# Another order of work in each step, and x3 summed from the unmoved halves first

**Profile.** One profiled execution on the slowest core, in us unless ns is written; L12 is line 12 of the kernel. 1 busy time (PEld: TensorE's weight loads), 2 busy tenths in 40 slices (PEclk: granted clock), 3 DMA queues, 4 the chain that ended last, 5 costly groups with the idle time before them and its releaser, 6 DMA issues.

```text
span 825.5 us, 14431 instructions
## 1 busy us (share of the span) xinstructions
PE 723.0 (88%) x3608; PEld 579.4 (70%) x3609; DVE 541.4 (66%) x963; ACT 303.7 (37%) x531; POOL 355.5 (43%) x288
## 2 busy tenths in 40 slices
PE   2789798989999899999899998989989898999962
PEld 2567677868777677877677786767768676877752
DVE  8675476666757666666757566675766667576555
ACT  3453343434333343433334343423434242343220
POOL 2244355353535455352535535253544535352342
PEclk9799899999999999999999999999999999999976
DMA  5642424233343513333342413334232323423311
GB/s 165 148 159 82 99 65 97 66 94 81 78 104 79 105 57 82 75 99 88 83 101 69 99 51 83 96 84 100 67 89 74 99 70 84 98 64 79 85 43 26
DMA packets 70638, 71.59 MB, mean 87 GB/s; under 512 B 13228, under 2 KB 58296, under 8 KB 70584
## 3 DMA queue, kind: packets, MB, share of 16 engines
q1 hardware_dynamic: 70584, 71.04, 33.8%
HBM read 62.60 MB, written 8.39 MB: 86 GB/s over the span
## 4 chain that ended last, share of the span: by engine, by line
PE 54%; DVE 25%; issue 8%; ACT 7%; POOL 2%; DMA 2%; SPq 1%; DVEq 0%; ACTq 0%; POOLq 0%
PE bank L486 8%; PE bank L491 8%; PE bank L487 8%; PE bank L660 8%; PE bank L684 4%; DVE x1p L1311 4%; DVE x3lo L1231 3%; ACT x3lo L836 3%; DVE t2p L1205 3%; PE bank L670 2%; DVE x L1305 2%; DVE x L1237 2%; PE bank L692 2%; PE bank L569 2%; PE bank L570 2%
## 5 line engine op out<-in xcount | busy, mean ns | idle before, releaser
L854 ACT ACTIVATE hp<-bank 128x512 fp32r<-128x512 f32 x128 | 76.1, 595 | 100.2 <-PE bank L560 87.4
L1191 DVE SCALAR_TENSOR_TENSOR hp<-bank,hp 128x512 fp32r<-128x512 f32 x128 | 88.0, 688 | 36.1 <-ACT hp L854 34.3
L487 PE MATMUL bank<-x1p,w_wi 128*128 128x512 f32 x256 | 103.4, 404 | 0.0
L486 PE MATMUL bank<-x1p,w_wi 128*128 128x512 f32 x256 | 103.2, 403 | 0.0
L491 PE MATMUL bank<-x1p,w_wi 128*128 128x512 f32 x256 | 103.2, 403 | 0.0
L486 PE MATMUL bank<-hp,w_wo 128*128 128x512 f32 x256 | 101.8, 398 | 0.0
L487 PE MATMUL bank<-hp,w_wo 128*128 128x512 f32 x256 | 101.6, 397 | 0.0
L491 PE MATMUL bank<-hp,w_wo 128*128 128x512 f32 x256 | 101.4, 396 | 0.0
L1490 POOL TENSOR_TENSOR wa<-wa_raw,wa 128x320 fp32r<-128x320 f32 x16 | 14.1, 881 | 182.7 <-ACT wa L836 182.7
L1532 POOL TENSOR_TENSOR y<-y,gains 128x512 f32<-128x512 f32 x31 | 41.0, 1323 | 72.5 <-DMA gains<-in_prof_g 36.8
L660 PE MATMUL bank<-w_sub,x2p 128*128 x496 | 66.2, 287 | 4.0 <-DVE x2p L1217 4.0
(11 more groups left out here) (224 smaller groups left out, 1567.4 us busy)
## 6 DMA issues: line engine op xcount, KB each, us to landing
adds<-in_prof_adds SPq DMA_DIRECT2D x124, 128.0 KB, 2.9
wb_raw<-in_lora_b SPq DMA_DIRECT2D x128, 80.0 KB, 3.3
x_in<-in_xT SPq DMA_DIRECT2D x128, 64.0 KB, 1.9
out_rows<-y SPq DMA_DIRECT2D x128, 64.0 KB, 2.0
sub_bias<-in_sub_b SPq DMA_DIRECT2D x124, 64.0 KB, 2.7
gains<-in_prof_g SPq DMA_DIRECT2D x124, 64.0 KB, 2.5
wa_raw<-in_lora_a SPq DMA_DIRECT2D x32, 80.0 KB, 1.9
x<-in_weights SPq DMA_DIRECT2D x4, 512.0 KB, 4.4
```

The costliest lines, as they stand in the source:

```text
L486: nc.tensor.matmul(bank, w(0), x(0), start=first, stop=False)
L487: nc.tensor.matmul(bank, w(1), x(0), start=False, stop=False)
L854: nc.scalar.activation(hp[:, m % 2, 0, :], h_bank[m % 2][:, :], ACT.Relu).then_inc(h_hi, 1)
L1191: V.scalar_tensor_tensor(out=hp[:, m % 2, 1, :], in0=h_bank[m % 2][:, :], scalar=0.0, in1=f32(hp[:, m % 2, 0, :]), op0=ALU.max, op1=ALU.su ...
```

**Old kernel.**

| | before |
|---|---|
| time, median of 3 | 825.79 us |
| the profiled execution: its own time, its span | 827.29 us, 825.5 us |
| mean granted clock of TensorE | 0.969 of full speed |
| TensorE matmul busy | 723.0 us (88%) |
| VectorE busy | 541.4 us (66%) |
| ScalarE busy | 303.7 us (37%) |
| GpSimd busy | 355.5 us (43%) |
| chain that ended last | PE 54%, DVE 25%, issue 8%, ACT 7% |

**Computes.**

```python
# each line: x = x + f(x); ids pick one matrix per row (128 rows, 64 tokens, D = 256)
t   = einsum('bsd,brd->bsr', x, lora_A[lang]);  x = x + einsum('bsr,bdr->bsd', t, lora_B[lang]) + emb[lang]
h   = x @ wi.T + 2 * ((x @ cwi_a.T) @ cwi_b.T) + expert_lora(x, expert, ewi_a, ewi_b)     # 1024 wide
h   = relu(h)
x   = x + h @ wo.T + 2 * ((h @ cwo_a.T) @ cwo_b.T) + expert_lora(h, expert, ewo_a, ewo_b)
x   = x + einsum('bnh,boh->bno', x, W[expert]) + b[expert]
z   = relu(einsum('bsh,bhk->bsk', x, down_w[profile]) + down_b[profile])                  # 128 wide
y   = x + einsum('bsk,bkh->bsh', z, up_w[profile]) + up_b[profile]
x   = x + (y - mean(y)) * rsqrt(var(y) + 1e-5) * g[profile] + ln_b[profile]
```

**Modification.** TensorE: `hidden`, `outputs`, `t1` and `y_of` are cut into two pieces each, which are placed apart. The last slice's t2 products of the tail's block now stand within `hidden` 0, and its x2 products behind `hidden` 1. In the first half, y begins ahead of x3 of the second half and ends behind it; `outputs` 4 stands ahead of `hidden` 5. In the second half, y begins ahead of `hidden` 7 and ends between the two pieces of t1. ScalarE and VectorE take their pieces in another order too. In `x3_`, VectorE first adds bias and the halves that stay at their partitions, straight from PSUM, and adds the moved halves (`x3lo`) to that in one operation; before, it added the bias to the moved halves and then the two halves of the banks. The matmuls, the tiles and the transfers are the same in number and size. In the preamble and the last tail the cut pieces stand one behind the other as before (those two places are left out here).

```diff
@@ -543,7 +543,7 @@
             def w_of(t, lo, n=P):
                 return lambda part: t[:, part, lo:lo + n]
 
-            def hidden(n, par, m):
+            def hidden_of_x1(n, par, m):
 
                 if m >= 2 or not first_block(n):
                     pe.wait_ge(h_lo, 8 * n + m - 1)
@@ -552,6 +552,10 @@
                     wait_chunk(pe, WI_CHUNKS[m // 4])
                 for k in range(KD):
                     mm3(bank, w_of(w_wi, k * F + m * P), lambda part: x1p[:, par, part, k, :], k == 0, False)
+
+            def hidden_of_t1(n, par, m):
+
+                bank = h_bank[m % 2][:, :]
                 if m == 0:
                     pe.wait_ge(wb_hi, n + 1)
                     pe.wait_ge(wb_lo, n + 1)
@@ -560,6 +564,10 @@
                 nc.tensor.matmul(bank, wb[:, par, m * P:(m + 1) * P], t1p[:, :], start=False,
                                  stop=True).then_inc(h_psum, 1)
 
+            def hidden(n, par, m):
+                hidden_of_x1(n, par, m)
+                hidden_of_t1(n, par, m)
+
             def piece(par, j):
 
                 return wa[:, par, j * P:(j + 1) * P]
@@ -569,7 +577,10 @@
                 nc.tensor.matmul(t2_bank[:, :], piece(par, KD + m), hid(0), start=first, stop=False)
                 return nc.tensor.matmul(t2_bank[:, :], piece(par, KD + m), hid(1), start=False, stop=last)
 
-            def outputs(n, par, m):
+            def hidden_rows(m):
+                return lambda part: hp[:, m % 2, part, :]
+
+            def t2_of(n, par, m):
 
                 if first_block(n) and m in (0, 4):
                     wait_chunk(pe, WO_CHUNKS[m // 4])
@@ -579,13 +590,19 @@
                     pe.wait_ge(t2_masked, n)
                 pe.wait_ge(h_hi, 8 * n + m + 1)
                 pe.wait_ge(h_lo, 8 * n + m + 1)
-                hid = lambda part: hp[:, m % 2, part, :]
-                last = t2_over(par, m, hid, m == 0, m == KF - 1)
+                last = t2_over(par, m, hidden_rows(m), m == 0, m == KF - 1)
                 if m == KF - 1:
                     last.then_inc(t2_psum, 1)
+
+            def x2_of(m):
+
                 for k in range(KD):
-                    last = mm3(x2_bank[k][:, :], w_of(w_wo, m * D + k * P), hid, m == 0, False)
+                    last = mm3(x2_bank[k][:, :], w_of(w_wo, m * D + k * P), hidden_rows(m), m == 0, False)
                 last.then_inc(h_used, 1)
+
+            def outputs(n, par, m):
+                t2_of(n, par, m)
+                x2_of(m)
 
             def t0(blk, par):
                 if first_block(blk):
@@ -607,13 +624,15 @@
                                                 start=part == 0, stop=part == 1)
                     last.then_inc(x1_psum, 1)
 
-            def t1(blk, par):
+            def t1_hi_of_x1(blk, par):
                 pe.wait_ge(x1_full, 2 * blk + 2)
                 pe.wait_ge(x1_hi, blk + 1)
                 pe.wait_ge(wa_hi, blk + 1)
                 pe.wait_ge(wa_lo, blk + 1)
                 for k in range(KD):
                     nc.tensor.matmul(t1_bank[:, :], piece(par, k), x1p[:, par, 0, k, :], start=k == 0, stop=False)
+
+            def t1_lo_of_x1(blk, par):
                 pe.wait_ge(x1_lo, blk + 1)
                 for k in range(KD):
                     last = nc.tensor.matmul(t1_bank[:, :], piece(par, k), x1p[:, par, 1, k, :], start=False,
@@ -699,15 +718,26 @@
                             window(lambda part: zpads[own][:, part, :], r),
                             lambda part: w_up[:, part, bass.ds(ps[r] * D, D)])
 
-                pe.wait_ge(zt_hi, 2 * blk + half + 1)
-                for t in range(PAIRS):
+                def hi(t):
                     for r in (2 * t, 2 * t + 1):
                         mm_hi_rows(*operands(r), r % 2 == 0)
-                    if t == 0:
-                        pe.wait_ge(zt_lo, 2 * blk + half + 1)
+
+                def lo(t):
                     for r in (2 * t, 2 * t + 1):
                         last = mm_lo_rows(*operands(r), r % 2 == 1)
-                last.then_inc(y_psum, 1)
+                    return last
+
+                def begin():
+                    pe.wait_ge(zt_hi, 2 * blk + half + 1)
+                    hi(0)
+
+                def end():
+                    pe.wait_ge(zt_lo, 2 * blk + half + 1)
+                    lo(0)
+                    hi(1)
+                    lo(1).then_inc(y_psum, 1)
+
+                return begin, end
 
             def first_front():
 
...
@@ -728,14 +759,16 @@
                 if not main:
                     first_front()
                     return
-                hidden(n, par, 0)
+                hidden_of_x1(n, par, 0)
+                if tail:
+                    t2_of(blk_t, 1 - par, KF - 1)
+                hidden_of_t1(n, par, 0)
                 if first_block(n):
                     pe.wait_ge(factor_split, 4)
                     common(4)
-                if tail:
-                    outputs(blk_t, 1 - par, KF - 1)
                 hidden(n, par, 1)
                 if tail:
+                    x2_of(KF - 1)
                     x2_cols(blk_t, 1 - par)
                 hidden(n, par, 2)
                 if first_block(n):
@@ -761,10 +794,13 @@
                     zt(blk_t, 0)
                 outputs(n, par, 3)
                 if tail:
-                    y_of(blk_t, 0, ps)
+                    begin, end = y_of(blk_t, 0, ps)
+                    begin()
+                    pe.wait_ge(zt_biased, 2 * blk_t + 1)
                     x3_of(blk_t, 1, es)
+                    end()
+                outputs(n, par, 4)
                 hidden(n, par, 5)
-                outputs(n, par, 4)
                 if tail:
                     pe.wait_ge(y_rows, 2 * blk_t + 1)
                     x3t(blk_t, 1)
@@ -780,11 +816,16 @@
                     zt(blk_t, 1)
                 if front:
                     x1_cols(blk_f)
+                if tail:
+                    begin, end = y_of(blk_t, 1, ps)
+                    begin()
                 hidden(n, par, 7)
-                if tail:
-                    y_of(blk_t, 1, ps)
                 if front:
-                    t1(blk_f, 1 - par)
+                    t1_hi_of_x1(blk_f, 1 - par)
+                if tail:
+                    end()
+                if front:
+                    t1_lo_of_x1(blk_f, 1 - par)
                     outputs(n, par, 6)
 
             def last_outputs(blk, par):
...
@@ -967,10 +1010,10 @@
                 h(n, 1)
                 if tail:
                     x2(blk_t, 1 - par, 0)
+                h(n, 2)
                 if front:
                     act.wait_ge(h_psum, 8 * n)
                     x_hi(blk_f, 1 - par)
-                h(n, 2)
                 if tail:
                     x3_lo(blk_t, 0)
                 h(n, 3)
@@ -978,25 +1021,26 @@
                     x3t(blk_t, 0)
                     x2(blk_t, 1 - par, 1)
                     z_(blk_t, 0)
+                    zt(blk_t, 0)
                 h(n, 4)
                 if first_block(n):
                     late(4)
                 if tail:
-                    zt(blk_t, 0)
                     x3_lo(blk_t, 1)
+                if front:
+                    lora_hi(blk_f, 1 - par)
+                if tail:
+                    x3t(blk_t, 1)
                 h(n, 5)
                 if first_block(n):
                     late(5)
                 if front:
-                    lora_hi(blk_f, 1 - par)
-                if tail:
-                    x3t(blk_t, 1)
-                if front:
                     act.wait_ge(x1_psum, 2 * blk_f)
                     t0(blk_f)
+                if tail:
+                    z_(blk_t, 1)
                 h(n, 6)
                 if tail:
-                    z_(blk_t, 1)
                     zt(blk_t, 1)
                 if front:
                     x1_hi_of(blk_f, 1 - par)
@@ -1198,9 +1242,11 @@
                 return V.tensor_tensor(dst.rearrange("p (r c) -> p r c", c=SEQ),
                                        bank[:, :].rearrange("p (r c) -> p r c", c=SEQ), m, ALU.mult)
 
-            def t2(blk):
+            def t2_mask(blk):
                 dve.wait_ge(t2_psum, blk + 1)
                 masked(t2f[:, :], t2_bank, 1, blk).then_inc(t2_masked, 1)
+
+            def t2lo(blk):
                 dve.wait_ge(t2_hi, blk + 1)
                 V.tensor_tensor(t2p[LO, :], t2f[LO, :], f32(t2p[LO, :]), ALU.subtract).then_inc(t2_lo, 1)
 
@@ -1225,16 +1271,16 @@
                     dve.wait_ge(landed, 16 * HR * (2 * blk + half + 1))
 
             def x3_(blk, half, own=0, bank_of=x3_bank):
+                dve.wait_ge(x3_psum, 2 * blk + half + 1)
+                wait_tables(blk, half, own, bias_landed)
+                dve.wait_ge(out_rows, 2 * blk)
+                bias = bias_of[own].rearrange("p t c -> p (t c)")
+                even, odd = bank_of[half]
+                V.tensor_tensor(x3[0:SEQ, half, :], even[0:SEQ, :], bias[0:SEQ], ALU.add)
```

(65 more changed lines are left out.)

**Effect.** New time over old: 0.9575, so faster.

The changed kernel takes 790.99 us (790.33 to 791.72); beside it the kernel before took 825.79 us (825.31 to 827.67). The ratio is 0.9575, 95% interval 0.9558 to 0.9592: 34.8 us less.

The account below looks back on a forecast made before the run. TensorE, stopped only by waits for VectorE, was taken as the bound; 1.4 + 0.8 + 0.2 - 0.1 = 2.3 us a step, 32 us over 14 steps, plus about 1 us in the last tail, gave 793 us, 781 to 810 us (8 in 10).

Parts of the forecast that it names:

- TensorE bounds the steady steps and only its waits can shrink: TensorE in the steady steps: no matmul is removed, only waits of 1.4, 1.2 and 0.8 us a step can shrink.
- The t2 wait, 1.4 us a step back: TensorE's wait for t2's low part: earlier t2 products and an earlier mask give back nearly all of 1.4 us a step.
- the danger (830 us): VectorE's new order, hidden 7 behind y, statistics and t1, costs t2 and outputs 2.5 us a step; slower: chance 0.04.
- The x3 wait, 0.8 us a step back: TensorE's wait for x3: the 1.50 us bias addition leaves the chain behind ScalarE's move, and the wait of 0.8 us vanishes.
- The x1 wait, "stays for the most part, 0.2 us back": TensorE's wait for x1's low part, 1.2 us a step: VectorE's chain keeps its order, so only 0.2 us returns.
- 0.1 us lost at outputs 5: TensorE's outputs 5: VectorE's later low part of hidden 5 may cost some 0.1 us a step.
- The 1 us forecast for the last tail: The last tail, behind the steady steps: x3's new sum saves about 1 us there.

**Why the prediction was right, and where its steps were off.**

The time forecast was 793 us, between 781 and 810 us, and 790.99 us was measured. The main cause is the one that was argued: in each step TensorE stopped for two results of VectorE, and the change makes both ready before TensorE comes to them, but for at most 0.06 us. One is x3, which is x with the experts' matrix product and bias added; the other is the low part of t2, the low-rank product of the hidden layer, which VectorE first masks and then splits. TensorE waited 11.4 us for x3 and 19.4 us for t2 over 14 steps; those waits are gone, and a step fell from 47.5 to 44.9 us. The runs show what does it. x3's new sum alone, put into the kernel before, brought the time from 826.6 to 805.9 us. With two changes of VectorE's order added (the mask of t2 first, and at the end of the step y ahead of the low part of hidden 7, the last of the eight slices of the hidden layer) it was 796.7 us, and the whole change makes 791.0 us. With x3's sum taken out of the changed kernel it took 24.8 us more.

- **"TensorE bounds the steady steps and only its waits can shrink": right.** Its busy time stayed (723.0 and 720.4 us), its waits in the 14 steps fell by 33.6 us, the time by 34.8 us.
- **The t2 wait, 1.4 us a step back: right in size, half right in its reason.** The forecast named the mask going ahead of the low part of hidden 0, and t2's products starting a matmul earlier with one more matmul behind them. The first is needed: with the mask put back, a wait of 13.5 us returned and the kernel took 813.7 us. The second is not: with these products in their old place it took 791.5 us. Two things the forecast did not name. The order at the end of the step is needed too: y, its statistics and their aggregation now go ahead of the low part of hidden 7. With VectorE's old end of the step the kernel took 806.1 us: normalize, which needs GpSimd's deviation and stands in front of the mask, then stood 1.10 us for it, and t2's low part ran beside GpSimd (1.36 us in the mean, 0.74 us in the kernel after). That reordering was listed as the danger (830 us); it was a part of the gain. And nearly half of the old wait was the low part's own length: it took 1.32 us in the mean of the 14 steps and 0.68 us where GpSimd's multiplication by the gains had not started ahead of it, which makes, as an estimate, 8.9 of the 19.4 us. In the kernel after it took 0.68 or 0.69 us in 13 of the 14 steps.
- **The x3 wait, 0.8 us a step back: the mechanism was right, the term too small.** The forecast was that unmoved halves and bias are added while ScalarE moves the others. The wait itself was 0.8 us, but x3's new sum alone took 1.5 us off each step (47.47 to 45.92 us). Two things were left out. It cut the t2 wait by 5.5 us, 0.4 us a step: t2's low part ran beside GpSimd's multiplication less often, its mean fell from 1.32 to 0.93 us, and 14 times that difference is the 5.5 us. And a stop costs more than its row of idle time: before t2's product in one step of the kernel before, the last matmul started at 409.43 us and the next at 411.47 us, where matmuls in a run start 0.23 us apart, so 1.81 us were lost; the row says 1.64 us, since a matmul's modelled end lies 0.17 us behind the next one's start. A step of before had about four such stops, one of after has two. The mechanism holds for the first half of the rows, where x3 now comes 2.72 us after the start of the move instead of 4.25 us in the steps compared. In the second half that way is longer than before (4.09 and 3.43 us), and there the order of the work keeps TensorE from standing: with the old sum put back, it waited for x3 in the first half alone.
- **The x1 wait, "stays for the most part, 0.2 us back": right that it stays, wrong in the 0.2 us.** TensorE's products for t1 need the low part of x1. The rows fell from 17.3 to 13.3 us with the new wait for y's Relu counted in, but the first of TensorE's products for x1 and those that use x1's low part stand 5.95 us apart before and 5.96 us after. The way through the x1 sum on VectorE, ScalarE's copy (1.06 us) and VectorE's low part (2.3 us) is as long as before, and part of the wait moved forward to y's second half, as was said. What the forecast took as a fixed price is not one: GpSimd's multiplication by the gains started 0.07 us ahead of that low part in every steady step of both kernels, and where no GpSimd instruction had started it took 1.23 us. No run moves the two apart, so whether the remaining 1 us a step of waits would go with it is not shown.
- **"0.1 us lost at outputs 5", since the low part of hidden 5 comes later on VectorE: no such wait is in the trace.** The forecast's terms made 2.3 us a step, 2.6 us were measured. The idle rows alone fell by 2.4 us a step; most of the rest is, as an estimate, what a stop costs beyond its row, 0.17 us for each of about two stops fewer. The 1 us forecast for the last tail is 1.6 us in the trace (79.5 to 77.9 us from the last of the 14 products to the end).

On the meeting with GpSimd, the Trainium skill, "SBUF — State Buffer", section "Who interferes with whom", says that a VectorE instruction with two inputs in SBUF contends with a GpSimd instruction that reads SBUF, and that the order of issue decides which of the two is blocked. The traces agree: beginning 0.25 us after GpSimd's 1.26 us multiplication, t2's low part ended 0.56 us after it (411.33 and 410.77 us), and it took 0.68 us where it began 0.02 us ahead of that multiplication. On the idle rows, the Trainium skill, "Trainium Kernel Development and Optimization", section "Performance Expectations", says that matmul busy time is a poor measure of how close a kernel is to the chip's limit, because matmuls are pipelined. The trace agrees: matmuls of 0.40 us start 0.23 us apart, so 0.17 us of each stop is counted as busy.

Open is how the last 5.7 us, from 796.7 us to 791.0 us, divide among the other reorderings. The kernel with x3's sum and the two changes of VectorE's order still had a wait of 7.1 us for VectorE's x2 sum, which the change puts ahead of the low part of hidden 1; that this move is the reason was not run by itself. Nor were the two changes of VectorE's order run without x3's new sum.

**What to carry to other kernels.**

Where the bounding engine stops for a result, look at the chain behind it for what need not be in series: here an addition that waited for a move could use what was already in place, and one instruction of another block stood in front of the mask. Look also for a wait of the helper engine in front of that chain, as normalize's for GpSimd: each of these alone brought a stop back. Compare an instruction's length with its shortest elsewhere in the trace: three instructions of these chains took 1.57, 1.50 and 2.31 us while GpSimd worked beside them, and 0.68, 0.69 and 1.23 us where it had started nothing ahead of them. When a stop is priced from a row of idle time, add what the pipeline loses at each stop, and judge a moved wait by the distance of two fixed instructions, not by the row.

**What was not expected of the hardware.**

A subtraction of VectorE with both inputs in SBUF (t2's low part) took 0.68 us alone and 1.57 us when GpSimd's multiplication had started 0.25 us ahead of it; started 0.02 us ahead of GpSimd it kept its 0.68 us, and GpSimd's took 1.82 instead of 1.26 us. So a shift of a few hundredths of a microsecond decides which of the two engines pays, and an edit at x3 changed the cost of t2. Taking one part out of the kernel after cost 15.1 us (the new end of VectorE's step), 22.7 us (the mask of t2 first) and 24.8 us (x3's new sum), 62.6 us together, though the whole change brings 34.8 us: the parts are not additive, since each removes a delay that is enough by itself to make TensorE stop.
